# Moving the next turn's four value products behind the gated unit, with other banks for the second norm's products

**Profile.** One profiled execution on the slowest core, in us unless ns is written; L12 is line 12 of the kernel. 1 busy time (PEld: TensorE's weight loads), 2 busy tenths in 40 slices (PEclk: granted clock), 3 DMA queues, 4 the chain that ended last, 5 costly groups with the idle time before them and its releaser, 6 DMA issues.

```text
span 2076.2 us, 43467 instructions
## 1 busy us (share of the span) xinstructions
PE 1820.0 (88%) x18196; PEld 1068.3 (51%) x18228; DVE 1319.3 (64%) x2760; ACT 762.9 (37%) x1442; POOL 271.9 (13%) x222
## 2 busy tenths in 40 slices
PE   7888988889898898988989889898998988988988
PEld 3545545455455544555445554455544555544644
DVE  6766557665677556775567755677556775477654
ACT  3224252243433434324343244332453324533234
POOL 2010110101101111011010110111102101021010
PEclk9999999999999999999999999999999999999999
DMA  5001100011000200002000020000200002000020
GB/s 188 8 1 18 17 6 7 1 20 14 6 7 3 26 8 6 7 2 27 6 6 7 2 31 2 7 6 2 31 2 7 6 2 31 2 7 1 3 31 7
DMA packets 27764, 29.78 MB, mean 14 GB/s; under 512 B 3684, under 2 KB 26004, under 8 KB 27156
## 3 DMA queue, kind: packets, MB, share of 16 engines
q1 hardware_dynamic: 27572, 27.01, 6.8%
HBM read 12.06 MB, written 2.36 MB: 7 GB/s over the span
## 4 chain that ended last, share of the span: by engine, by line
PE 57%; DVE 25%; ACT 8%; issue 4%; DMA 3%; SPq 2%; ACTq 0%; DVEq 0%
PE bank L975 6%; PE bank L770 5%; PE bank L1000 5%; PE bank L990 4%; DVE ls L1543 3%; PE bank L712 3%; DMA phi<-parts 3%; DVE ftm L1462 3%; PE bank L802 3%; DVE parts L1472 2%; SPq L458 2%; ACT phi L1320 2%; DVE lc L1525 2%; PE bank L1013 2%; ACT phi L1190 2%
## 5 line engine op out<-in xcount | busy, mean ns | idle before, releaser
L1706 DVE TENSOR_REDUCE amx<-bank 128x2 f32<-128x512 f32 x256 | 161.9, 685 | 68.5 <-PE bank L1013 68.5
L1286 ACT ACTIVATE silu<-bank 128x512 f32<-128x512 f32 x144 | 84.9, 596 | 279.4 <-PE bank L975 266.8
L1694 DVE TENSOR_TENSOR mh<-bank,silu 128x512 f32<-128x512 f32 x144 | 99.6, 692 | 132.1 <-PE bank L990 129.4
L1000 PEld LDWEIGHTS bank<-w_mw,mh 128*128 128x128 f32 x1152 | 137.1, 192 | 25.4 <-issue 25.4
L975 PE MATMUL bank<-xn2T,w_mw 128*128 128x512 f32 x288 | 148.3, 634 | 0.0
L1000 PE MATMUL bank<-w_mw,mh 128*128 128x128 f32 x1152 | 143.4, 278 | 0.0
L510 POOL TENSOR_TENSOR xB<-xn2T,lsq 128x512 f32<-128x512 f32 x32 | 40.8, 1275 | 777.8 <-ACT lsq L1292 777.8
L1531 DVE TENSOR_REDUCE lmx<-bank 128x4 f32<-128x512 f32 x128 | 79.5, 684 | 98.0 <-PE bank L770 98.0
L1543 DVE RECIPROCAL ls<-bank 128x256 f32<-128x256 f32 x64 | 112.1, 1752 | 39.8 <-PE bank L822 39.6
L712 PE MATMUL bank<-hT,w_wqkv 128*128 128x512 f32 x256 | 119.1, 603 | 5.8 <-ACT hT L1260 5.7
L491 POOL TENSOR_TENSOR lc<-lc,ls 128x512 f32<-128x512 f32 x32 | 40.7, 1273 | 613.0 <-DVE lc L1501 613.0
(11 more groups left out here) (295 smaller groups left out, 3721.1 us busy)
## 6 DMA issues: line engine op xcount, KB each, us to landing
phi<-parts SPq DMA_DIRECT2D x96, 64.0 KB
lc<-parts SPq DMA_DIRECT2D x96, 64.0 KB
w_mw<-in_mw SPq DMA_DIRECT2D x3, 1152.0 KB
x_in<-in_x SPq DMA_DIRECT2D x8, 256.0 KB, 2.8
out<-res SPq DMA_DIRECT2D x8, 256.0 KB, 2.3
w_wqkv<-in_wqkv SPq DMA_DIRECT2D x2, 768.0 KB, 7.0
w_w<-in_w SPq DMA_DIRECT2D x1, 682.0 KB, 4.1
mh<-in_rotary SPq DMA_DIRECT2D x1, 512.0 KB, 5.6
```

The costliest lines, as they stand in the source:

```text
L1000: last = mm(bank_of("final")[:, t], mh[:, (2 * q + i) % 4, t], W["mw2"][:, ORDER[q], i, :], start=(q == 0 and j == 0 and i == 0), stop=Fal ...
L1286: A(silu[:, n % 2, :], bank_of("moe_g", n)[:], ACT.Silu).then_inc(sem["moe_silu"], 1)
L1694: V.tensor_tensor(mh[:, n % 4, :], bank_of("moe_u", n)[:], silu[:, n % 2, :], ALU.mult).then_inc(sem["moe_h"], 1)
L1706: V.tensor_reduce(amx[:, 2 * b:2 * b + 2, h], bank_of("att_max", n)[:].rearrange("p (t k) -> p t k", t=2), AX.X, ALU.max).then_inc(sem["at ...
```

**Starting point.**

- time before, median of 3: 2084.98 us (2077.65 to 2086.27)
- the profiled execution's own time: 2078.01 us
- its span in the profile: 2076.2 us
- mean granted TensorE clock: 0.949
- TensorE busy: 1820.0 us (88%)
- VectorE busy: 1319.3 us (64%)
- ScalarE busy: 762.9 us (37%)
- chain that ended last: TensorE 57%, VectorE 25%, ScalarE 8%, DMA 3%
- L1525, a VectorE multiply of queries or keys by their inverse norm: 128, mean 678 ns

**Computes.**

```python
x = L0_attn_x                                   # (16, 256, 128)
xn = _layernorm(x)
x = x + favor_attention(xn) + local_ffn(xn)     # local_ffn: two layers
xn = _layernorm(x)                              # the second norm
x = x + attention(xn) + experts(xn)             # 8 experts, top 2, and a shared one

def layer(x, wqkv, ...):                        # one local layer
    h = shift_token(x)
    q, k, v = split(h @ wqkv)                   # v: the value products, 4 per turn and layer
    q, k = rotary_xpos(l2norm(q) * qs, l2norm(k) * ks)
    x = x + local_attention(q, k, v) @ wo       # windows of 64
    h = layernorm(shift_token(x)) * lg + lb
    a, g = split(h @ w1 + b1)
    return x + (a * gelu(g)) @ w2 + b2          # the gated unit

def experts(x):
    logits = x @ Wr * SCALE                     # "route" in the kernel
    ...                                         # top 2, softmax, weighted experts
```

**Patch.** All four value products of the next turn's layer 0 stand ahead of the second norm's transposes, on TensorE and on ScalarE; the one behind att_v and the one in layer 0 are gone from there. The transposes get bank 7, the logits bank 1 and the two projections banks 0 and 2 by name. The projections and the logits still take a step of the short ring; the transposes, and layer 0's fourth value product, no longer do at their old place.

```diff
-        EARLY = 3
+        EARLY = 4
...
-                 "five": range(0, 5), "seven": [0, 1, 2, 3, 4, 7, 5], "acc": [6], "tail": [7, 5], "spare": [7], "late": [5]}
+                 "five": range(0, 5), "seven": [0, 1, 2, 3, 4, 7, 5], "acc": [6], "tail": [7, 5], "spare": [7]}
...
-                   ... "favor_v": "spare", "att_v": "acc", ...}
+                   ... "favor_v": "spare", "xn2T": "spare", "att_v": "acc", ...}
+        PLACE = {("route", 0): 1, ("att_qk", 0): 0, ("att_qk", 1): 2}
...
-            ring = "late" if (name, k, ahead) == ("loc_v", 2, 1) else ("quad", "wide", "quad", "wide1")[k // 4] if name == "loc_max" else ...
-            i = RINGS[ring][turns_of[ring] % len(RINGS[ring])]
+            ring = ("quad", "wide", "quad", "wide1")[k // 4] if name == "loc_max" else ...
+            i = PLACE[name, k] if (name, k) in PLACE else RINGS[ring][turns_of[ring] % len(RINGS[ring])]
...
             job("loc_sum", l, "loc_sum", l + 1)
-            job("loc_v", TT * l + TT - 1, "loc_v", TT * l + TT)
+            if l:
+                job("loc_v", TT * l + TT - 1, "loc_v", TT * l + TT)
...
         job("xnT", 0, "xnT", 1, ahead=1)
-        for j in range(2):
+        for j in range(EARLY):
             job("loc_v", j, "loc_v", j + 1, ahead=1)
...
         job("att_v", 0, "att_v", 1)
-        job("loc_v", 2, "loc_v", 3, ahead=1)
...
# TensorE, a local layer
-                    values(3)
+                    if l:
+                        values(3)
...
# TensorE, behind layer 1's gated unit
                 if it + 1 < TURNS:
-                    for j in range(2):
+                    for j in range(EARLY):
                         early_value(it + 1, j)
...
                 last.then_inc(sem["att_v_ps"], 1)
-                if it + 1 < TURNS:
-                    early_value(it + 1, 2)
...
# ScalarE
                 if it + 1 < TURNS:
-                    early_value(it + 1, 0)
+                    for j in range(EARLY):
+                        early_value(it + 1, j)
                 act.wait_ge(sem["xn2T_ps"], now("xn2T_ps", 1))
...
-                if it + 1 < TURNS:
-                    early_value(it + 1, 1)
...
                 gates(0)
-                if it + 1 < TURNS:
-                    early_value(it + 1, 2)
```

More of the change, by code:

```diff
@@ L269, in build @@
                    "route_T": "seven", "moe_g": "seven", "moe_w": "seven", "moe_u": "seven", "att_max": "seven",
-                   "att_nmT": "seven", "favor_qk": "seven", "favor_v": "spare", "att_v": "acc", "att_sT": "five", "loc_pv": "norm", "loc_nmT": "rows", "favor_out": "norm"}
+                   "att_nmT": "seven", "favor_qk": "seven", "favor_v": "spare", "xn2T": "spare", "att_v": "acc", "att_sT": "five", "loc_pv": "norm", "loc_nmT": "rows", "favor_out": "norm"}
+        PLACE = {("route", 0): 1, ("att_qk", 0): 0, ("att_qk", 1): 2}
         turns_of = {n: 0 for n in RINGS}
@@ L275, in job @@
         def job(name, k, freed_by, count, ahead=0):
-            ring = "late" if (name, k, ahead) == ("loc_v", 2, 1) else ("quad", "wide", "quad", "wide1")[k // 4] if name == "loc_max" else "long" if (name, k) in LONG else RING_OF[name] if name in RING_OF else "short"
-            i = RINGS[ring][turns_of[ring] % len(RINGS[ring])]
+            ring = ("quad", "wide", "quad", "wide1")[k // 4] if name == "loc_max" else "long" if (name, k) in LONG else RING_OF[name] if name in RING_OF else "short"
+            i = PLACE[name, k] if (name, k) in PLACE else RINGS[ring][turns_of[ring] % len(RINGS[ring])]
             turns_of[ring] += 1
```

**Predicted.** It took the path after the second norm to run through logits, VectorE's routing chain and the stacks' DMAs, with values off it. Sum: 2085 - 6 (logits) + 10 (layer 1 masks) + 2 (layer 0) = 2091, called 2090 us; range 2073 to 2104.

**Effect.** The edit cost 0.87% of the run time.

The changed kernel takes 2100.13 us, the median of 4 runs (2097.37 to 2101.8), against 2081.61 us (4 runs, 2077.65 to 2086.27) of the kernel before. The ratio is 1.0087, 95% interval 1.0057 to 1.0116: slower by 18.5 us, or 2.3 us per turn: a small loss, clear of the noise.

A forecast was written before the change was run, and what follows sets the result against it.

The forecast's parts named there:

- the side effect that it named: Short jobs' six-bank ring: one job less shifts every later short job by one bank; +10 us in layer 1, +2 in layer 0.
- Layer 1's masks wait two multiplies longer, +10 us: Layer 1's window masks: second mask's new bank makes them wait two more VectorE multiplies, about +1.3 us in 8 turns, +10 us.
- One more mask behind the last multiply in layer 0, +2 us: Layer 0's window masks: one more falls behind VectorE's last multiply, 0.2 us, +2 us.
- The value product taken out of layer 0 lay in VectorE's shadow, nothing gained: Layer 0: the fourth value product lay in the shadow of VectorE's inverse root, so removing it gains nothing.
- The logits at the full clock, -6 us: After the second norm: logits take 1.02 instead of 1.88 us, moving the stacks' DMAs 0.9 us earlier; 7 turns, -6 us.
- its way to 2098 us: Strongest way to slower: about 2 us idle remain before the logits, clock still falls, longer DMA waits lower it again; slower 0.3.

**Why the prediction came out as it did.**

The prediction said 2090 us, in a range of 2073 to 2104, and held no change that counts for likeliest. The kernel took 2100.13 us against 2081.61 us before: inside the range, 10 us above the forecast, and slower by 0.87% (0.57 to 1.16). The main cause of the outcome is the side effect that it named, the ring of banks that moved by one, so that in both local layers TensorE's window masks wait for later work: with the ring stepped back and everything else of the change kept, the kernel took 2081.65 us, ratio 1.0002, against 2100.13 us.

- **Layer 1's masks wait two multiplies longer, +10 us: right.** The second mask's bank was now the last one that VectorE frees. The products of the maxima started at 11.88 us after the inverse root in place of 10.65, in the mean: 1.23 us, 9.8 us in 8 turns, and later in every turn. The whole stage grew by 6.7 us only, as 3.3 us came back in the products behind (33.1 us in 8 turns, before 36.4). With layer 1's banks alone put back the kernel took 2087.89 us, ratio 1.0042 in place of 1.0087, which is 0.45% or 9 us.
- **One more mask behind the last multiply in layer 0, +2 us: mis-sized.** The stage from inverse root to first maxima's negatives grew by 14.3 us. The products start 0.84 us later in the mean (15.22 us after the root, before 14.38), which is 6.7 us, and they meet TensorE's half clock in all 8 turns, where before 3 of 8 did: the 96 products of a turn then take 3.6 to 4.6 us and not 2.63, in sum 32.4 us and not 24.9. About half of it hangs on the banks: with the ring stepped back and the value product still out the stage was at +7.4 us, with starts at 14.68 us and products of 29.9 us. All three kernels with the shifted banks in layer 0 had +14.3, +11.6 and +11.2 us in this stage, three with the old banks there +7.4, +5.9 and +4.7. In device time layer 0's banks alone brought 0.16% (ratio 1.0071), which isn't clear of the interval, but on top of layer 1's they brought 0.4% (1.0002 in place of 1.0042), 8 us, which is.
- **The value product taken out of layer 0 lay in VectorE's shadow, nothing gained: right on the gain, but the stage pays for its absence.** TensorE now waits 1.8 us there for the inverse norms, before 0.36 us, and its clock falls in all 8 turns within 6 us after the root; before, it did so in 5. With old banks in both kernels, the stage was at +7.4 us without the product and at -0.4 us with it made and stored there again (starts at 14.68 and 14.12 us, products of 29.9 and 26.4 us). The prediction had put this at nothing. In device time it is not shown on its own: those two kernels took 2081.65 and 2079.67 us, and the first of them also has the quicker logits. A product that nobody reads, put into that place with the ring stepped back, gave 2078.39 against 2081.65 us: within the uncertainty.
- **The logits at the full clock, -6 us: right to the attention maxima, and not kept behind them.** With two more value products in the idle time it fell from 3.01 to 1.30 us and the logits took 1.06 us in 6 of 7 turns. From norm to attention maxima the 8 turns gained 6.1 us. The projections' gain of more than 1 us per turn vanished in the wait for the DMAs, as foreseen: that wait grew from 19.2 to 37.0 us in all. But the prediction priced that longer wait at nothing. In the second turn it went from 1.18 to 4.68 us, the clock fell, and the two gate products behind it took 3.78 us in place of 1.98; that turn lost 4.5 us behind the wait. The 8 turns lost 6.6 us there. It had named longer waits that lower the clock only as a part of its way to 2098 us, whose other part, a clock that falls ahead of the logits all the same, did not come in 6 of 7 turns; that 2098 lies near 2100.13 is luck. That the longer waits make these 6.6 us is not shown: the kernel with the value product back in layer 0, whose waits sum to 24.2 us, had +4.9 us in the same stage.
- **The first turn's preparation** was left out of the sum. It grew by 2.8 us, of which 0.9 us is a later arrival of a weight. The five other kernels with four early products had +0.6 to +1.5 us there, and the one with three +0.7 us, so about half of the 2.8 us is of this execution alone.

In sum, 2 + 10 - 6 became 14.3 + 6.7 - 6.1 + 6.6 + 2.8 in the profile. The prediction counted starts of instructions, and in layer 0 half of the growth is products that ran at the lower clock. The mean granted clock, 0.949 before and 0.941 after, doesn't tell the causes apart: with the ring stepped back it was 0.942, in a span of 2083.8 us. What the ring brings back is therefore mostly waits: of 16.2 us between these two profiles, the earlier starts of the products are 9.6 us in layer 1 and 4.3 us in layer 0, and layer 0's quicker products 2.5 us. The Trainium skill, "TensorE: Matmul & The Clock Gate", Part 1, states that the array's clock is gated to one of two rates by how busy it has been of late. The traces agree with the two rates: windows without a change read 0.50 or 1.00, as in the second turn (last section), and a window that holds a change reads between, as 0.57 below.

Two stretches of the windows view show it in layer 0, sixth turn. First the kernel before, at the products of the maxima (length, busy us of PE, PEld, DVE, ACT, POOL, then PEclk, DMA share, GB/s):

```profile
1336.20:1342.20 6.00, 3.18 (x36) 1.43 (x36) 5.95 (x12) 0.00 (x0) 0.00 (x0) 0.95 0.00 0
1342.20:1348.20 6.00, 5.72 (x157) 3.73 (x166) 2.69 (x6) 0.60 (x1) 0.00 (x0) 1.00 0.01 3
```

And the kernel after, at the same work:

```profile
1353.30:1360.30 7.00, 3.94 (x44) 1.72 (x40) 6.19 (x12) 0.00 (x0) 0.00 (x0) 0.98 0.00 0
1360.30:1364.30 4.00, 4.00 (x97) 3.08 (x96) 0.00 (x0) 0.00 (x0) 0.00 (x0) 0.57 0.01 4
```

And with the ring stepped back, at the same work:

```profile
1337.50:1344.50 7.00, 4.41 (x51) 1.97 (x51) 6.16 (x12) 0.00 (x0) 0.00 (x0) 0.97 0.00 0
1344.50:1348.50 4.00, 4.00 (x100) 2.90 (x100) 0.07 (x1) 0.00 (x0) 0.00 (x0) 0.57 0.02 4
```

In all three the array is busy for 53 to 63% of the time ahead of the products. After the change the clock falls just as they begin, and so it does with the old banks and the value product out, so in this turn the fall can't be put down to the shifted banks. The kernels with the value product out, padded or not, met the half clock there in 5 to 8 of the 8 turns, the one with the product back in 4, the kernel before in 3.

What stays open: the split of layer 0's stage between the mask that starts late, the missing product and the chance of where the clock falls. Each stage sum comes from one profiled execution per kernel. The parts put back one at a time (0.45% and 0.16%) also don't add up to both (0.85%); the rest, 5 us, is no larger than the intervals allow.

**What to carry to other kernels.**

A ring that deals out buffers in the order of a list couples everything behind an entry to it: taking one job out renumbers all later ones. Keep the step in the ring when a job moves out, and ask first which wait each neighbour's new bank carries; here that one step was worth 18 us, and no product had to move back for it. Work that is moved away leaves idle time behind where it stood, which can cost the clock there. Filling idle time on TensorE can win the clock for what follows (the logits took 1.06 us in place of 1.88), but ahead of a wait for something else, here DMAs, it mostly lengthens that wait: of 14.3 us won from the norm to att_v 8.3 were lost again by the first maxima, and no kernel of this case was faster than the one before by more than its interval.

**What the runs showed of the hardware.**

- At one place, with the same 0.69 us wait behind it, idle times of 3.01 and 2.16 us were followed by the half clock in all seven turns (logits of 1.64 to 1.88 us), and one of 1.30 us in 6 of 7 turns was not (1.06 us). The idle time alone doesn't decide: with layer 1's banks alone put back, and again 1.30 us, the logits took 1.06 us in three turns and 1.56 to 1.88 us in the other four.
- In one kernel the clock fell in other places from turn to turn, though the instructions were the same: before the change layer 0's maxima ran at the full clock in five turns and partly at the half in three. The Trainium skill, "TensorE: Matmul & The Clock Gate", Part 1, says of a kernel's start that the place where the clock rises varies between runs of one kernel. The turns here show the like for its falls within one execution. A few us between two variants can be this alone: the five turns took 2.63 us for these products and the three 3.68 to 4.10 us.
- The same wait for DMAs was followed by the full clock at 1.18 us, and at 4.68 us by the half clock, for about 9 us. Length alone doesn't decide here either: behind the waits of 6.66 to 6.87 us in the first, third and fourth turn the clock was back within 5 us. The windows after those waits, first the kernel before, second turn:

```profile
477.00:481.00 4.00, 3.93 (x19) 1.68 (x20) 3.50 (x6) 1.79 (x3) 0.05 (x1) 1.00 0.00 0
481.00:485.00 4.00, 4.00 (x32) 2.54 (x30) 3.01 (x6) 0.00 (x0) 1.23 (x1) 1.00 0.00 0
```

and the kernel after, same turn:

```profile
483.67:487.67 4.00, 4.00 (x12) 1.60 (x12) 2.48 (x4) 0.60 (x1) 0.00 (x0) 0.50 0.00 0
487.67:492.00 4.33, 4.33 (x9) 1.41 (x9) 1.75 (x3) 1.19 (x2) 1.26 (x1) 0.50 0.00 0
```
